# Inverting the second layer's query denominators in one piece, with the projection in the middle of the chunk

## The diff under test

In the second layer's query pass VectorE no longer inverts the denominators in three pieces of 427, 427 and 426 columns behind the second, third and fourth segment. It inverts all 1280 columns behind the second segment, multiplies the queries in five pieces of 256, and adds the bias rows there. TensorE's product with `Mx` comes behind its second segment instead of the fourth; VectorE's sum of that product comes between the third and the fourth segment instead of behind the fourth.

```diff
                     else:
-                        ch.loop(c, 7)
-                        thirds = (0, 427, 854, KD * CN)
-
-                        def inverse(k):
-                            q = slice(thirds[k], thirds[k + 1])
-                            do(v.tensor_scalar(flat(ex)[:, q], ps[:, q], 1e-6, None, ALU.max))
-                            do(v.reciprocal(flat(ex)[:, q], flat(ex)[:, q]))
-                            return v.tensor_tensor(QT[:, q], QT[:, q], flat(ex)[:, q], ALU.mult)
-
+                        ch.loop(c, 3)
                         segment(L, c * parts + at0, n0, 1, 2)
                         held("b_den_in_psum", c + 1)
-                        inverse(0)
-                        segment(L, c * parts + at0, n0, 2, 3)
-                        inverse(1)
-                        segment(L, c * parts + at0, n0, 3, 4)
-                        inverse(2).then_inc(S["b_q_scaled"], 1)
+                        do(v.tensor_scalar(flat(ex), ps[:, 0:KD * CN], 1e-6, None, ALU.max))
+                        do(v.reciprocal(flat(ex), flat(ex)))
+                        for j in range(CT):
+                            q = slice(j * D, (j + 1) * D)
+                            i = v.tensor_tensor(QT[:, q], QT[:, q], flat(ex)[:, q], ALU.mult)
+                        i.then_inc(S["b_q_scaled"], 1)
                         for j in range(CT):
                             i = v.tensor_tensor(rows(c, j), rows(c, j), brow[:, 0, :], ALU.add)
                         do(i)
+                        segment(L, c * parts + at0, n0, 2, 3)
                         held("b_y_in_psum", c + (NC + 1))
                         v.tensor_tensor(rows(c), rows(c), ps[:, 3 * B:3 * B + CT * D].rearrange("p (j f) -> p j f", f=D), ALU.add).then_inc(S["b_y_read"], 1)
+                        segment(L, c * parts + at0, n0, 3, 4)
                 ch.end(NC)
...
                         across(lambda k, m: KS[:, m, :], lambda m: QT[:, m * CN:(m + 1) * CN], lambda m: (m,)).then_inc(S["b_den_in_psum"], 1)
-                        segment(L, c * parts + at0, n0, 1, 4)
+                        segment(L, c * parts + at0, n0, 1, 2)
                         held("b_q_scaled", c + 2)
                         held("b_y_read", v5(L, c))
                         for j in range(CT):
...
                         i.then_inc(S["b_y_in_psum"], 1)
-                    if L == 0:
-                        segment(L, c * parts + at0, n0, 5, 7)
+                    segment(L, c * parts + at0, n0, (5, 2)[L], (7, 4)[L])
```

## The computation

```python
def _L1_gnn_ref(x, edge_index, W, b):
    ...
    agg = jax.ops.segment_sum(msg, col, num_segments=N)
    return agg @ W.T + b

def _L1_mix_ref(x, Wq, Wkv, Wproj, bproj):
    ...
    q = jax.nn.elu(q) + 1.0
    k = jax.nn.elu(k) + 1.0
    k_sum = k.sum(axis=2)
    D_inv = 1.0 / jnp.maximum(jnp.einsum('bhnd,bhd->bhn', q, k_sum), 1e-06)
    context = jnp.einsum('bhnd,bhne->bhde', k, v)
    attn = jnp.einsum('bhnd,bhde->bhne', q, context) * D_inv[..., None]
    out = attn.transpose(0, 2, 1, 3).reshape(B, N, C)
    out = jnp.einsum('bnc,oc->bno', out, Wproj) + bproj
    return out
```

## Baseline

| | before |
|---|---|
| time, median of 3 runs | 1743.48 us (1743.19 to 1750.77) |
| profiled execution | 1743.75 us, span 1742.0 us |
| mean granted TensorE clock | 0.872 |
| TensorE busy | 1329.4 us (76%) |
| VectorE busy | 875.9 us (50%) |
| GpSimd busy | 915.0 us (53%) |
| ScalarE busy | 388.4 us (22%) |

### One profiled run, no edit

One profiled execution on the slowest core, in us unless ns is written; L12 is line 12 of the kernel. 1 busy time (PEld: TensorE's weight loads), 2 busy tenths in 40 slices (PEclk: granted clock), 3 DMA queues, 4 the chain that ended last, 5 costly groups with the idle time before them and its releaser, 6 DMA issues.

```text
span 1742.0 us, 24562 instructions
## 1 busy us (share of the span) xinstructions
PE 1329.4 (76%) x5630; PEld 1031.1 (59%) x5631; DVE 875.9 (50%) x2998; ACT 388.4 (22%) x634; POOL 915.0 (53%) x954
## 2 busy tenths in 40 slices
PE   4778788887789957068277887877899781599996
PEld 3656566676667737067145655665677581366674
DVE  7974565555655566348522335666555442031314
ACT  3422223121220013057132210000000140233321
POOL 3127777777777710526677777777777003201111
PEclk8989989999989985579688888998999885799998
DMA  8614344343343310189454444444333004333410
GB/s 307 241 56 118 106 118 118 103 119 104 104 135 105 104 29 1 71 256 321 132 187 120 120 133 118 120 118 118 103 105 105 4 1 168 112 113 101 131 67 23
DMA packets 102916, 205.29 MB, mean 118 GB/s; under 512 B 20930, under 2 KB 64379, under 8 KB 101832
## 3 DMA queue, kind: packets, MB, share of 16 engines
q0 software_dynamic: 46048, 118.34, 22.8%
q1 hardware_dynamic: 56808, 86.27, 14.7%
HBM read 164.28 MB, written 50.09 MB: 123 GB/s over the span
## 4 chain that ended last, share of the span: by engine, by line
PE 35%; DVE 6%; issue 3%; DVEq 2%; ACT 2%; DMA 1%; POOL 1%; SPq 1%; POOLq 0%; ACTq 0%
PE ps L1513 12%; PE ps L1709 6%; PE ps L1698 6%; DVE TE L1147 2%; PE ps L1495 2%; PE ps L1402 2%; PE ps L1625 2%; PE ps L1610 1%; PE ps L1396 1%; POOL slots L548 1%; DVE oh L975 1%; SPq L394 1%; DMA acc<-both 1%; PE ps L1523 1%; DVE X L1192 1%
## 5 line engine op out<-in xcount | busy, mean ns | idle before, releaser
L1513 PE MATMUL ps<-ring,oh 128*128 x2336 | 589.4, 410 | 124.6 <-DVE oh L975 117.8
L1513 PEld LDWEIGHTS ps<-ring,oh 128*128 128x128 f32 x2336 | 468.9, 205 | 241.5 <-issue 169.2
L526 POOL DMA_INDIRECT ring<-table,src x392 | 378.7, 966 | 118.5 <-issue 117.0
L526 POOL DMA_INDIRECT ring<-both,src x392 | 376.3, 960 | 121.9 <-issue 121.3
L975 DVE TENSOR_SCALAR oh<-iota,dst 128x128 f32 x1168 | 260.8, 308 | 324.2 <-PE ps L1513 233.3
L548 POOL DMA_INDIRECT slots<-X,sidx x50 | 50.2, 1003 | 213.7 <-DVEq L1290 110.0
L567 POOL DMA_INDIRECT out_dram<-Wk,oidx x32 | 31.4, 982 | 209.7 <-DVEq L1350 188.2
L1709 PE MATMUL ps<-ring,acc 128*128 128x256 f32 (+1 forms) x512 | 112.6, 381 | 0.8 <-ACT acc L828 0.8
L1698 PE MATMUL ps<-xT,ring 128*128 128x489 f32 x256 | 108.7, 584 | 1.1 <-issue 1.1
L1709 PEld LDWEIGHTS ps<-ring,acc 128*128 128x128 f32 (+1 forms) x512 | 94.4, 186 | 17.3 <-ACT acc L828 1.5
L1332 DVE TENSOR_TENSOR Wk<-ps,lng 128x768 f32<-128x768 f32 x7 | 6.7, 958 | 192.4 <-PE ps L1709 192.4
(11 more groups left out here) (323 smaller groups left out, 1764.7 us busy)
## 6 DMA issues: line engine op xcount, KB each, us to landing
ring<-w_dram SPq DMA_DIRECT2D x16, 1024.0 KB, 6.7
slots<-acc SPq DMA_DIRECT2D x4, 1820.0 KB, 7.6
xT<-xnT_d SPq DMA_DIRECT2D x10, 640.0 KB, 4.5
ring<-table,src POOLq DMA_INDIRECT x392
ring<-both,src POOLq DMA_INDIRECT x392
ring<-ew_dram SPq DMA_DIRECT2D x32, 192.5 KB, 4.0
ring<-slots SPq DMA_DIRECT2D x10, 520.0 KB, 6.3
acc<-ew_dram SPq DMA_DIRECT2D x24, 192.5 KB, 4.2
```

What stands on the lines that cost most here:

```text
L526: gp.indirect_dma_start(ring4[:, g % R, j, 0:D], None, table[L], bass.IndirectOffsetOnAxis(ap=src[:, t:t + 1], axis=0)).then_inc(slot_in[g ...
L1513: i = mm(ps[:, bass.ds(((n + n0) % 2) * B + 6 * B, AP_)], oh[:, j, :], ring[:, bass.ds((g % R) * (GT * AP_) + j * AP_, AP_)], start=j == 0 ...
```

## Expected

TensorE was taken as the bound in the second layer's query pass, waiting for one-hots that VectorE makes late. Terms +3, about 0, +5.5 and -2.3 us summed to about +6 us: 1749 us, range 1743 to 1756.

## On the chip

New time over old: 0.9962, so close to no change.

| | before | after |
|---|---|---|
| time, median of 7 runs | 1743.48 us (1743.18 to 1750.77) | 1738.29 us (1735.56 to 1739.75) |
| ratio, 95% interval | | 0.9962 (0.9944 to 0.998) |
| profiled execution / its span | 1743.75 / 1742.0 us | 1739.52 / 1737.8 us |
| mean granted TensorE clock | 0.872 | 0.865 |
| TensorE busy | 1329.4 us | 1327.1 us |

The kernel is faster by 0.38%. The forecast was 1749 us, leaning slower.

What follows compares the result with a forecast made beforehand.

Steps and rivals of the forecast that it cites:

- The term put at nothing: End of the query pass: projection only moves, gap between it and the transposes shrinks from 2.87 to about 0.6 us, -2.3 us.
- The mis-sized term: VectorE's sum ahead of the last segment: 4.8 us against a step of 3.7, 1.1 us of waiting a chunk, +5.5 us.
- A smaller miss: Clock lost behind waits in the pass: one loss a chunk, on the projection, where there were one or two; about 0.
- the pass's waiting for the inverse: Query pass: TensorE waits 9.8 us a chunk for the one-piece inverse, perhaps 47 us in five chunks against 43.9, +3 us.
- the clearly slower case: Clock stays lower through projection and next step, about 2.2 us more in each of five chunks, 1760 us; slower 0.28.
- a wait that cost no clock: Query pass: the longer wait costs TensorE no clock at all, time falls to about 1736 us; faster 0.06.

Runs made afterwards that it cites:

- long fill: Kernel before, with 12 unused 128x256 products on TensorE behind the query pass, ahead of the wait for the finished sums: 1743.13 us, ratio 0.9988.
- short fill: Kernel before, with 6 unused 128x256 products on TensorE behind the query pass, ahead of the wait for the finished sums: 1742.97 us, ratio 1.000.

## Afterwards

### Why the prediction was wrong

The forecast was 1749 us (1743 to 1756), about 6 us slower; measured were 1738.29 us against 1743.48.

**The main cause of the measured gain** is not in the pass that was changed. With VectorE's last inverse and TensorE's last projection ahead of the final segment, TensorE runs its segment steps right up to the aggregation stage: its idle time there fell from 2.17 us ahead of the projection and 2.87 us behind it to 1.11 us. The stage's first transposes ran at the higher clock in both kernels (granted 1.00, 1.31 us); behind them the clock now stays up longer (granted 0.95 instead of 0.73 over the stage's first 11 to 13 us), the first two products take 4.58 and 6.41 us instead of 7.63 each, and the stage takes 77.0 us instead of 82.5. Two interventions show it. Keeping TensorE idle for 4.89 us at that place in the changed kernel added 8.4 us for a delay of 3.8, and the stage took 83.4 us. Keeping TensorE busy with unused products ahead of the stage and in its first two chunks of five made the kernel before faster by 0.33% (0.9967, 0.9957 to 0.9978); the changed kernel with the same fill was only 0.0009 better (0.9958, 0.9944 to 0.9972).

The Trainium skill, "TensorE: Matmul & The Clock Gate", "Part 1: The HAM clock gate", states that the default is the lower of two levels, 1.2 and 2.4 GHz, and that activity releases the higher. The trace agrees: over the 11.4 us behind the 4.89 us of idling the granted clock was 0.57, near the lower level, and with the unused products 1.00.

**Two steps failed.** Between the forecast's sum of +6.2 us and the -4.2 us of the two traces lie 7.7 us in the pass, which was forecast 6.2 us longer and came out 1.5 us shorter, and 5.4 us in the stage behind it; the untouched code ahead of the pass took 2.7 us the other way.

**The term put at nothing** is at the end of the sum. It counted the shrinking gap between the last projection and the transposes as 2.87 us to about 0.6, -2.3 us, and stopped there. The gap itself went to 1.11 us, -1.8; what it left out is the clock in the stage behind the gap, -5.4 us. The forecast had priced the clock inside the pass but had no term for the stage that follows it.

**The mis-sized term** is the price of VectorE's sum of the projection, which now stands ahead of the last segment: +5.5 us for five chunks at 1.1 us. Measured were waits of 0.74 and 0.94 us in two chunks and none in three, 1.7 us. The forecast took 1.8 us for the sum, from another instruction, and added the 3.0 us that TensorE needed to restart behind an inverse, 4.8 us in all. In the chunk with the 0.74 us TensorE restarted 3.2 us after the sum began. The sum itself took 1.49 us, in the kernel before too. And from its start to the next one-hots passed 2.0 us, as long as from the start of a 0.60 us multiply before the change (1149.55 to 1151.60 us), which fits VectorE preparing the next segment while its instruction runs. So the longer instruction cost little. With the sum put behind the last segment these waits were gone and the pass was 3.2 us shorter, 1.4 us of it in faster projections.

**A smaller miss**: the clock lost inside the pass was forecast unchanged, one loss a chunk where there were one or two. Seven steps behind a wait lost 13.9 us in all before (against 3.74 us for one step and 7.46 for two), five projections lost 11.6 us after (7.56, 7.20, 6.07, 7.18 and 6.34 us against 4.56): -2.3 us. With the waits and the gap, the terms named here make up 6.2 of the pass's 7.7 us; what shortened it by the other 1.5 us stays open.

**What held**: the pass's waiting for the inverse was forecast at 47 us and was 46.3, against 43.9 before. The pass as a whole was forecast about 6 us longer and came out 1.5 us shorter; that small change hides two large ones. The one-piece inverse with the projection left at the end took 1767.4 us (1.0132, 1.0105 to 1.016): TensorE waited once for 13.6 to 14.7 us a chunk, where the three shorter inverses had made it wait up to three times, 8.3 us in the third chunk, and the pass grew by 24 us. With the projection alone moved to the middle it took 1735.8 us: the projection's 4.56 us of work need no one-hots and cover the bias rows and the start of the next segment.

**The rivals**: the clearly slower case (the clock low through projection and next step) did not come: the steps behind the projection ran at full speed, 7.47 us for two. Its price of 2.2 us a chunk follows from none of the rows shown with it. The time is near the 1736 us named for a wait that cost no clock, but not by that way, since each projection lost 1.5 to 3.0 us to the clock; that it is near is luck.

**What stays open**: with unused products only ahead of the stage the traces showed a stage of 76.9 us (long fill) and 79.3 us (short fill), while the times were 0.9988 (0.9974 to 1.0003) and 1.000 (0.9987 to 1.0012) of the kernel before. For the short fill this is less than its trace promises. In the same way the fill shortened the changed kernel's stage from 76.9 to 74.0 us in the traces and its time only from 1738.58 to 1737.86 us. So the 5.4 us of one pair of traces are a rough figure: the kernel as it was before, without a fill, has one trace, and how often the second product keeps the clock over many executions wasn't measured.

### What to carry to other kernels

Look at what follows the changed stretch: a few microseconds of idle TensorE at the end of one stage can cost more in the next, by its clock, than the idle time itself (here 8.4 us for 3.8). Where a long VectorE operation stops TensorE, put next to it TensorE work that doesn't depend on what VectorE makes afterwards; the same one-piece inverse took 1767.4 or 1735.8 us, depending only on where the projection stood. Price an added VectorE instruction by when the next one starts: here the next one-hots began 2.0 us after the start of an instruction of 1.49 us and of one of 0.60 us alike.

### What the runs showed of the hardware that was not expected

The aggregation stage's length went with TensorE's activity ahead of it, though not by the last gap alone: 76.9 and 77.0 us behind an idle time of 1.11 us, 79.0 behind 2.86, 82.5 behind 2.17 and 2.87 with a projection between, 83.4 behind 4.89, and 75.2 with products in its gaps. With the gap of 2.87 us filled but for 0.27 it was 79.3 us: the second product fell to a granted clock of 0.60, though no gap since the last projection was longer than 2.53 us.

The unaltered part of the kernel ahead of the pass varied by 3.2 us between traces. At 801 us the changed kernel's trace was 0.24 us ahead of the other, and at the pass 2.65 us behind; part of this is in steps behind equal waits, 6.16 us in the kernel before and 6.72 in the changed one, and 6.46 and 6.75. "TensorE: Matmul & The Clock Gate" in the Trainium skill, "What's actually happening", calls the number of matmuls at the lower clock variable from run to run, which agrees with these steps of unequal length.
